# Cross-attention on 8 cores: per-head division and low part of the result, from VectorE's queue to GpSimd's

### Which function is being tuned?

```python
def _lora_linear(x, W, A, B):
    return x @ W + SCALING * (x @ A @ B)          # SCALING = 2, rank 16
q = _lora_linear(hidden_states, Wq, Aq, Bq)       # 4 x 512 x 1024, 32 heads of 32
k = _lora_linear(traces, Wk, Ak, Bk)              # 4 x 1601 x 256, 8 key heads, each used by 4 query heads
v = _lora_linear(traces, Wv, Av, Bv)
scores = jnp.einsum('bhqd,bhtd->bhqt', q, k) / sqrt(HD)
attn = jax.nn.softmax(scores, axis=-1)
context = jnp.einsum('bhqt,bhtd->bhqd', attn, v)
out = _lora_linear(context, Wo, Ao, Bo)
return hidden_states + out
```

### Which lines change?

The division and the low part of heads 0 to 6 are issued by GpSimd: the division behind the addition of tile 5, the low part behind that of tile 9 (both of these additions are DMA issues). Those of head 7 stay with VectorE. What they read and write, and the semaphores they wait for, are the same.

```diff
-DIVIDE_SLOT = 7
+DIVIDE_BEHIND, LOW_BEHIND = 5, 9
 HIGH_SLOT = 8
-LOW_SLOT = 11
@@ GpSimd
+            def divide(n):
+                pool.wait_ge(recip_done, (n + 1) * len(RECIP_SLOTS))
+                nc.gpsimd.tensor_tensor(attn[:, :], context[:, 0, :], recip, ALU.mult).then_inc(attn_done, 1)
+
+            def attn_low(n):
+                pool.wait_ge(attn_hi, n + 1)
+                nc.gpsimd.tensor_tensor(attn_parts[:, n, 1, :], attn[:, :], attn_parts[:, n, 0, :].bitcast(F32),
+                                        ALU.subtract).then_inc(attn_lo, 1)
+
             for n in range(NKV):
                 for i, (j, tile) in enumerate(ADD_ORDER):
                     add_tile(n, j, tile)
                     if (n, i) == (0, 1):
                         add_values(NT - 1)
+                    if n >= 1 and tile == DIVIDE_BEHIND:
+                        divide(n - 1)
+                    if n >= 1 and tile == LOW_BEHIND:
+                        attn_low(n - 1)
@@ VectorE, in each slot
-                    if n >= 1 and t == DIVIDE_SLOT:
-                        divide(n - 1)
-                    if n >= 1 and t == LOW_SLOT:
-                        attn_low(n - 1)
@@ VectorE, behind the last head
-            divide(NKV - 1)
-            attn_low(NKV - 1)
+            divide_last()
+            attn_low_last()
```

More of the change, by code:

```diff
@@ L734, in take_reciprocals, with divide_last, attn_low_last @@
                     nc.vector.transpose(recip, columns.unsqueeze(2).broadcast_to([P, QN // HD, HD])).then_inc(recip_done, 1)
-            def divide(n):
-                dve.wait_ge(recip_done, (n + 1) * len(RECIP_SLOTS))
+            def divide_last():
+                dve.wait_ge(recip_done, NKV * len(RECIP_SLOTS))
                 nc.vector.tensor_tensor(attn[:, :], context[:, 0, :], recip, ALU.mult).then_inc(attn_done, 1)
-            def attn_low(n):
-                dve.wait_ge(attn_hi, n + 1)
-                nc.vector.tensor_tensor(attn_parts[:, n, 1, :], attn[:, :], attn_parts[:, n, 0, :].bitcast(F32),
+            def attn_low_last():
+                dve.wait_ge(attn_hi, NKV)
+                nc.vector.tensor_tensor(attn_parts[:, NKV - 1, 1, :], attn[:, :], attn_parts[:, NKV - 1, 0, :].bitcast(F32),
                                         ALU.subtract).then_inc(attn_lo, 1)
```

### What does the profiler show before the change?

How to read it: one execution, slowest core, us unless ns; L and a number is a source line. 1 busy time by engine, 2 the same in 40 slices (tenths; PEclk the granted TensorE clock), 3 DMA queues, 4 the chain that set the end, 5 groups by cost and what they waited for, 6 DMA issues and landing times.

```text
span 335.8 us, 6048 instructions; the slowest of 8 cores (332.1 to 335.8 us)
## 1 busy us (share of the span) xinstructions
PE 311.4 (93%) x2404; PEld 234.0 (70%) x2404; DVE 214.5 (64%) x287; ACT 193.2 (58%) x368; POOL 126.9 (38%) x92
## 2 busy tenths in 40 slices
PE   3799989999979999999999999999999999899995
PEld 3789979999979986666566555655555655566674
DVE  2479891433839997775867868868867964620053
ACT  3375762442821147775766766867847857955620
POOL 2000520110500114466365365554545744725510
PEclk9899979999999999999999999999999999999999
DMA  6997979995083000791981962954985807925833
GB/s 168 250 331 227 247 219 235 268 268 153 0 210 76 0 2 0 133 208 34 187 187 31 174 169 47 191 136 85 166 245 98 156 0 135 203 104 100 152 128 125
DMA packets 22636, 49.08 MB, mean 146 GB/s; under 512 B 2768, under 2 KB 12496, under 8 KB 22608
## 3 DMA queue, kind: packets, MB, share of 16 engines
q1 hardware_dynamic: 18000, 31.92, 34.6%
q0 software_dynamic: 4608, 16.78, 26.8%
HBM read 23.82 MB, written 3.15 MB: 80 GB/s over the span
## 4 chain that ended last, share of the span: by engine, by line
PE 70%; DVE 12%; DMA 9%; ACT 3%; POOL 2%; issue 1%; SPq 1%; ACTq 0%; POOLq 0%
PE bank L956 14%; PE first L929 13%; PE bank L942 13%; PE first L989 7%; DVE part_max L703 6%; PE bank L970 5%; DMA wq_raw<-in_wq 5%; PE bank L851 4%; PE bank L841 4%; PE first L851 3%; PE bank L853 2%; POOL chunk L426 2%; DMA k_stack<-keys 2%; PE first L841 2%; DMA ctx_raw<-in_ctxT 2%; DVE attn_parts L742 2%
## 5 line engine op out<-in xcount | busy, mean ns | idle before, releaser
L584 ACT ACTIVATE probs<-bank 128x512 f32<-128x512 f32 (+1 forms) x208 | 113.3, 597 | 40.3 <-PE bank L942 37.6
L703 DVE TENSOR_REDUCE part_max<-first 128x1 f32<-128x804 f32 x128 | 121.7, 981 | 22.9 <-PE first L929 21.7
L929 PE MATMUL first<-k_stack,q_stack 96*128 96x402 f32 x256 | 69.2, 359 | 9.7 <-DVE part_max L703 7.2
L942 PE MATMUL bank<-q_stack,k_stack 128*128 128x512 f32 (+1 forms) x208 | 74.9, 418 | 1.4 <-ACT probs L584 1.4
L452 POOL TENSOR_TENSOR run_sum<-probs 128x1024 f32<-128x1024 f32 x24 | 58.8, 2448 | 42.7 <-ACT probs L584 24.1
L929 PEld LDWEIGHTS first<-k_stack,q_stack 96*128 96x128 f32 x256 | 44.1, 189 | 27.1 <-DVE part_max L703 16.2
L942 PEld LDWEIGHTS bank<-q_stack,k_stack 128*128 128x128 f32 (+1 forms) x208 | 37.0, 185 | 20.9 <-issue 10.3
L956 PE MATMUL bank<-probs,values 128*32 128x256 f32 (+1 forms) x832 | 51.5, 383 | 0.0
L450 POOL DMA_DIRECT2D run_sum<-probs x32 | 27.8, 870 | 46.3 <-DMA run_sum<-probs 24.0
L956 PEld LDWEIGHTS bank<-probs,values 128*32 128x32 f32 (+1 forms) x832 | 23.7, 109 | 22.2 <-ACT probs L584 8.1
L811 PE MATMUL first<-x_parts,chunk 128*128 128x256 f32 x192 | 28.6, 311 | 7.6 <-ACT chunk L472 5.1
(11 more groups left out here) (83 smaller groups left out, 335.5 us busy)
## 6 DMA issues: line engine op xcount, KB each, us to landing
run_sum<-probs POOLq DMA_DIRECT2D x32, 512.0 KB, 5.4
k_stack<-keys SPq DMA_DIRECT2D x24, 201.0 KB, 4.1
wq_raw<-in_wq SPq DMA_DIRECT2D x7, 512.0 KB, 9.3
ctx_raw<-in_ctxT SPq DMA_DIRECT2D x16, 192.0 KB, 6.7
q_stack<-q_scr SPq DMA_DIRECT2D x24, 128.0 KB, 3.5
wo_raw<-in_wo SPq DMA_DIRECT2D x5, 512.0 KB, 5.4
wq_raw<-in_wkv SPq DMA_DIRECT2D x8, 256.0 KB, 4.0
ctx_raw<-in_ctxT SPq DMA_DIRECT2D x16, 128.0 KB, 4.0
```

The source lines that it names most:

```text
L584: nc.scalar.activation(probs[0:rows, t, h * BANK:(h + 1) * BANK], second[j % NSB][0:rows, :], ACT.Exp, scale=SCALE).then_inc(exp_done, 1)
L703: nc.vector.tensor_reduce(part_max[:, u, half:half + 1], first[:, 2 * half:2 * half + 2, 0:CH], AX.XY, ALU.max).then_inc(first_read, 1)
L929: last = nc.tensor.matmul(first[:, c, 0:CH], q_stack[n % NS][0:S3, u * P:(u + 1) * P], k_stack[n % NS][0:S3, c * CH:(c + 1) * CH], start=T ...
L942: nc.tensor.matmul(second[j % NSB][0:rows_of(kt), :], k_stack[n % NS][:, kt * P:kt * P + rows_of(kt)], q_stack[n % NS][:, h * BANK:(h + 1) ...
```

### How long did it take before?

| what (core 0, the slowest) | value |
|---|---|
| time of the profiled execution | 337.54 us |
| its span in the trace | 335.8 us |
| busy, TensorE / VectorE / ScalarE / GpSimd | 311.4 / 214.5 / 193.2 / 126.9 us |
| chain of waits by engine | TensorE 70%, VectorE 12%, DMA 9% |
| division on VectorE (L738), 128x256, x8 | 383 to 424 ns, median 404 |
| low part on VectorE (L742), 128x256, x8 | 426 to 2786 ns, median 1663 |
| addition of values on GpSimd (L419), 128x256, x12 | 736 ns mean |
| idle of TensorE from 152 to 325 us, before first scores (L929), waiting for maxima | 6.4 us in 13 waits |

### What was expected?

The prediction took TensorE to bound the attention stage, with VectorE mattering where late maxima hold TensorE back. Two long heads were to lose 0.95 + 1.10 = 2.05 us, giving 335.0 us, with a range of 332.8 to 337.3 us.

### What happened to the run time?

The kernel now needs 0.61% less time.

The changed kernel takes 336.63 us (median of 20 runs); the kernel before, run beside it, 339.16 us (median of 20 runs). The ratio is 0.9939, with a 95% interval of 0.9917 to 0.9961: 0.6% faster, some 2.1 us (0.0061 x 339.16). The ratio leaves out one run of the kernel before and two of the changed kernel that took 358 us or more; the quotient of the two medians, 0.9925, lies in its interval.

What follows compares the result with a forecast made beforehand.

Steps and rivals of the forecast that it cites:

- The main cause: Third and fifth heads: VectorE's low part waits out a GpSimd addition, holding back maxima and score products; 2.05 us in all.
- Most of the removed work: Attention heads: of some 14 us of divisions and low parts taken off VectorE, most lies off the path.
- the long wait: Low part behind a GpSimd addition: 2.53 and 2.70 us on the chain in two heads, 1.66 us in the others.
- One term of the size: Third head: its length falls from 24.50 to 23.55 us, 0.95 us less.
- The sum: The two long heads, 24.50 and 24.65 us against 23.55 us: 0.95 + 1.10 = 2.05 us less.
- the starting point: Whole kernel: the time before, 337.02 us, from which 2.05 us were taken for 335.0 us.
- The chances: Whole kernel: faster by over 1% 0.13, within 1% 0.79, slower by over 1% 0.08.
- GpSimd's price: GpSimd's queue, each head: two more operations of about 0.74 us each; the last two additions about 0.7 us later.
- its slack: Last GpSimd addition before the sums that read it: over 0.5 us left even with 2 us less on VectorE's side.
- the way to a slower kernel: GpSimd operations of 1.5 us or more, sums waiting at head ends, some 0.5 us in seven heads: 340.5 us; chance 0.08.

### Why the prediction came out as it did

**The main cause, as predicted.** A head is here the time from one copy of the context by ScalarE to the next. The prediction said that two of the heads were long because VectorE's low part, started beside a GpSimd addition, waits until that addition ends, and that the maxima behind it then hold TensorE's score products back. This is the cause of the gain. With the low part left on VectorE, three slots earlier where no addition runs, it takes 0.43 us instead of 1.66 to 3.16 us, and the kernel takes 0.9921 of the time before (0.9889 to 0.9954), no different from the change's 0.9939 (0.9917 to 0.9961). With the low part alone on GpSimd the ratio is 0.9928 (0.9894 to 0.9961), with the division alone there 1.000 (0.997 to 1.003).

In the kernel before, the low part of the third head ended at 194.56 us, 0.29 us behind the end of the addition (191.55 + 2.72 = 194.27 us); in the fourth head at 218.10 us, behind 217.81 us. VectorE's low part and the maxima behind it in the third head (core 0; start us, us, work), and then what follows the low part on the chain of waits:

```profile
191.94 2.62 DVE L742 TENSOR_TENSOR attn_parts<-attn,attn_parts 128x256 fp32r<-128x256 f32 x1
194.48 2.78 DVE L703 TENSOR_REDUCE part_max<-first 128x1 f32<-128x804 f32 x3
```

```profile
194.56 0.92 DVE part_max L703
195.52 0.64 PE first L929 x2
```

The Trainium skill has this rule: the page "SBUF — State Buffer", section "Who interferes with whom", says that a VectorE instruction with two SBUF inputs contends with a GpSimd instruction that reads SBUF, and that the one issued second blocks until the first has ended. The trace agrees: the low part has two SBUF inputs and lasts 0.43 us alone and 2.62 us behind an addition. On three other cores the record of the third head's low part starts 0.06 to 0.15 us before that of the addition, and the low part waits there all the same, for 3.09 to 3.16 us; so which of the two came first cannot be read so finely from the starts of the records. The same section says that `tensor_reduce` never contends on this chip; here too the trace agrees: four maxima in the fourth head, the first two of them within an addition (217.95 to 220.34 us), took 3.91 us together, 0.98 us each, the mean of all (981 ns).

**Most of the removed work is worth nothing, as predicted.** VectorE's busy time fell by 12.5 us and the time by some 2.1 us. The low part of 1.66 us in the second, fourth and sixth head cost nothing, just up to the limit: with the division alone on GpSimd it took 1.99 us in the second head, and that head grew by 0.32 us.

**Not all other heads were free of the long wait.** The prediction had the low part at 1.66 us in all heads but two. In the seventh it took 2.58 to 2.60 us on every core of the kernel before. The forecast did not suffer by it: no maximum stands behind the low part in that head, and it lasted 25.72 us with a low part of 2.60 us, where its shortest length in the changed kernel is 25.76 us. A long low part costs time only where TensorE waits for a maximum behind it.

**One term of the size was too small.** The sum was 0.95 + 1.10 = 2.05 us, a ratio of 0.9940. Over all eight cores the third head lost 1.19 us on average (24.73 to 23.54 us), the fifth 1.09 us (24.61 to 23.52 us) and the seventh 0.17 us: 2.45 us. The mis-sized term is the third head's. It was read from core 0, where the low part took 2.62 us, while on three other cores it took 3.09 to 3.16 us and that head lasted 24.97 to 25.04 us. The interval of the measured ratio, 0.9917 to 0.9961, is too wide to tell 2.05 from 2.45 us.

**The level was off.** The step that failed is the starting point: 2.05 us were taken off 337.02 us, the median of three runs, for 335.0 us. Over 20 runs the kernel before has a median of 339.16 us, 2.14 us more, and the changed one 336.63 us. Set against 337.02 us the new time is only 0.39 us lower, a fifth of the forecast drop; set against the runs beside it, 2.53 us. And 335.0 us would have been 4.16 us below 339.16 us, about twice the 2.1 us that the ratio gives. The chances put 0.79 on a difference within 1%, where the measured one lies; it is none the less a gain, as the interval ends at 0.9961.

**GpSimd's price was right, its slack only just.** The prediction took 0.74 us for each operation and about 0.7 us of delay for the two additions behind the low part, and left over 0.5 us before the sums that read the last addition. The records show 1.03 and 1.05 us, but the next operation starts 0.69 us after the low part's start (193.90 to 194.59 us). The slack in the third head is 0.58 to 1.35 us over the eight cores. On core 0, with 0.58 us, the two additions start 1.51 us later behind the context copy than before (19.86 against 18.35 us for the last): beside the low part's 0.7 us, the DMA issue for tile 9 ahead of them came 0.81 us later. The prediction did not have this delay; the 2 us that it allowed on VectorE's side covered it together with the shorter head. So the way to a slower kernel, operations of 1.5 us with the sums waiting for late additions, did not come about. With both of GpSimd's operations done twice the second to the sixth head still took 23.5 to 23.6 us, though the kernel's ratio to the one before was then 0.9973 (0.9945 to 1.0001) and its seventh head lasted 27.0 to 28.7 us on four cores.

What stays open: why the additions start late in the third and the fifth head and not in the second, fourth and sixth. In the third, GpSimd's DMA issue for tile 9, ahead of them, came 1.1 us later than in the second head, counted from the context copy (14.93 against 13.85 us), with ScalarE's exponentials no later; that leaves the accumulating DMA of an earlier tile, for which that issue waits too, but no run isolated it. Open, too, is why the seventh head is over 1 us longer on some cores, in the kernel before (27.05 us on one core) as in others.

### What carries over to other kernels?

If the mean duration of a VectorE operation is well above its shortest (here 426 ns at the least, 1663 ns in the median, 2786 ns at the most for one shape), part of its busy time may be waiting, as it was here: look at what GpSimd runs beside it. Moving it to GpSimd's own queue cured that here, and so did moving it a few slots within VectorE's queue, which is the smaller change. What a wait costs is read by heads or stages that differ only in that wait, on all cores, and the level from more than three runs, when the gain looked for is below 1%.

### What did the runs show of the hardware?

A blocked VectorE operation ends 0.27 to 0.30 us behind the GpSimd operation that it waits for, in the second to the seventh head of all eight cores of the kernel before (170.05 against 169.77 us in the second head of core 0). Beside a DMA issue of GpSimd it wasn't held back: with the low part three slots earlier on VectorE, it took 0.43 us from 187.09 us, within an issue that lasted from 187.00 to 187.86 us.

GpSimd's records overlap: an elementwise operation of 128x256 straight behind another instruction shows 1.05 us, but with GpSimd's two operations done twice, two of them in a row start 0.69 us apart (190.93 and 191.62 us, and the addition behind them at 192.31 us). For the queue, the distance of the starts counts, not the duration.
